# Depooling with the context rows scaled on VectorE and W1 split beside it, and integer mixing without GpSimd

## The chip, the cores and the metric

The kernel runs on one core of a Trainium2 chip. The metric is the device time of one execution in microseconds (us). A core has TensorE (matrix products), VectorE and ScalarE (elementwise work and reductions), GpSimd (the same, slower), SyncE (issues most transfers), and 16 DMA engines that move data between device memory and the on-chip SBUF. TensorE writes its products into PSUM. Each engine works through its own list of instructions in order; semaphores make one wait for another. In the profile the engines are PE (and PEld for its weight loads), DVE, ACT, POOL and SP.

## The reference, cut to what matters

Eight sequences of 224 rows of 512 go through a gated two-layer block. The change touches the first stage (depooling), the start of the second (ReLU network) and the middle of the last (a quantised gated network):

```python
# depooling; embeds = x (8,224,512), patch_embeds = ctx (8,750,1024)
h = rmsnorm(embeds, g_res) @ W_in.T + b_in            # embeds come layer-normed
h_patch = rmsnorm(patch_embeds, g_init)[..., :512]
s[t] = a * s[t-1] + bcoef * h_patch[t]                # scan over the patches
x = x + tanh(g_xattn) * (s[plug] + h)                 # plug: running count of patch ends - 1
# ReLU network
h = relu(norm(x) @ W1 + b1); x = x + tanh(g_ffn) * (h @ W2 + b2)
# ... queries, attention over ctx, output norm ...
# quantised network: gate and up are rounded to 16-bit whole numbers times one scale
inner = qdq(silu(qdq(gate))) * qdq(up)                # "mixing": a product of whole numbers
out = x + tanh(g) * (qdq(inner) @ w_down.T)
```

The scan has one constant factor, so the kernel replaces it by a product with a small matrix of powers exp(-dt * distance), built from `plug`.

## The kernel before, in words

All large products are done three times in fp32r halves: a value is split into a high part (a copy into fp32r, on ScalarE) and a low part (value minus high part), and `three` (lines 118 to 122) issues high x high, high x low, low x high. These are lines L120, L121, L122 of the trace.

**Depooling** (`phase_depool`, from line 129). The 1792 rows are four chunks of 448, a chunk is four tiles of 112 rows, two sequences of 224. For a chunk: statistics of x (`norm`, L345, L350, L352); the reciprocal root on GpSimd (`rstd`, L235 to L247); the normalisation on VectorE (L358); transposes on TensorE (L477); high part on ScalarE (`y_high`, L295), low part on VectorE (`y_low`, L376). For the patch matrix: equality tests (`equal`, L399), a count on TensorE (L487), `patch` (L407 to L413), `distance` (L367, L371), Exp and high part on ScalarE (`matrix`, L305, L309), low part (`m_low`, L387). For the context: squares with row sums on ScalarE (L288), the product with g_init on GpSimd (L256, tile `u32`, which is the weights' landing tile), the row scale on GpSimd (L258 to L264), high part (`u_high`, L301) and low part (`u_low`, L382). TensorE then does for each tile 12 products with the weights, two with the bias row (L508, L509) and three or six with the matrix, and VectorE's `close` (L393) adds the gated sum to x. The order of each engine is written out by hand; chunk c+1 is prepared between the four closes of chunk c. SyncE stores x1 chunk by chunk and waits for the last store before the phase ends with a barrier of all engines.

**ReLU network** (`phase_relu_ffn`). It loads x1's first chunk back, b1, b2, then W1 and W2 in eight parts of 1 MB, two in flight (L546, L652, L653, L662). ScalarE copies each part (L712), VectorE takes the low part (L775); between the first and the second stands the normalising of the first chunk (L565 to L579, L593, L599). VectorE enters the loop over the 16 blocks of 128 hidden units (L791, L793) only after all eight low parts.

**Mixing** (`phase_mix_down`). For twelve tiles of 128 x 1792: ScalarE scales up (L1980) and gate (L1981) and adds MAGIC = 1.5 * 2^23, which rounds to a whole number; GpSimd takes MAGIC from up again (L1965); VectorE takes it from gate and multiplies (L2006), then takes the maximum of the tile (L2009). W_down's four slabs are copied on ScalarE (L1984) and their low parts taken on GpSimd (L1968). After the twelfth maximum the scale of the product is known, and 14 row blocks are rounded (L1989, L1994, L2018) and multiplied with W_down.

## Time and profile before

The runs took 2851.17 us at the median (2848.41 to 2854.47, three runs). The profiled execution took 2855.63 us, of which the span from the first to the last instruction is 2853.5.

| stretch, us from the start | what it is | length | PE busy | DVE busy | ACT busy | POOL busy | clock |
|---|---|---|---|---|---|---|---|
| 0 to 46.22 | depooling up to the first close | 46.22 | 13.82 | 34.05 | 19.23 | 14.68 | 0.76 |
| 46.22 to 101.89 | first close of chunks 0, 1, 2 | 55.67 | 48.65 | 48.71 | 21.57 | 20.99 | 0.90, 0.94 |
| 101.89 to 143.01 | tail, to the last close | 41.12 | 36.47 | 21.52 | 6.30 | 8.95 | 0.96 |
| 143.01 to 189.05 | to the first down product of the ReLU network | 46.04 | 10.15 | 26.49 | 18.07 | 7.87 | 0.58 |
| 189.05 to 2657.38 | ReLU network, queries, attention, output, projections | 2468.33 | 2360.53 | 1490.12 | 1172.87 | 418.20 | 0.98 |
| 2657.38 to 2732.58 | mixing, to the first product with W_down | 75.20 | 1.43 | 65.74 | 49.40 | 46.10 | 0.50 |
| 2732.58 to 2853.5 | product with W_down | 120.92 | 117.05 | 33.38 | 39.79 | 0.00 | 0.98 |

Busy times are us of work of an engine in the stretch. The clock is the share of its full 2.4 GHz that TensorE was granted, on average; 0.50 is 1.2 GHz. TensorE's busy time is modelled at the ends of its instructions. The page's chain of waits gives TensorE for nearly the whole span, line L120, L121, L122 first.

### The profile page before, as it was taken

To read this page: it belongs to the slowest core of one execution; us is meant where nothing else is said; L and a number is where in the kernel's file an instruction comes from. 1 tells how busy PE (TensorE), PEld (TensorE's weight loads), DVE (VectorE), ACT (ScalarE), POOL (GpSimd) and SP (SyncE) were. 2 spreads that over 40 slices of the span, in tenths; PEclk is the share of its full clock that TensorE was granted. 3 is DMA by queue.
4 is the path that set the end of the run, shared out by engine and by line. 5 is a ranking of instruction groups with operands and counts; after the bars stand their busy time and mean duration, and the time that the engine had idled before them with its cause. 6 is when DMAs were issued, how large, how long until landed. Compare 5 with 4: busy or idle time off the path is not lost. (4 is left out here: it accounts for less than half of the span.)

```text
span 2853.5 us, 46381 instructions
## 1 busy us (share of the span) xinstructions
PE 2588.1 (91%) x16298; PEld 2386.3 (84%) x16298; DVE 1720.0 (60%) x2707; ACT 1327.2 (47%) x2294; POOL 516.8 (18%) x767
## 2 busy tenths in 40 slices
PE   5849999698999999999999999999999777999279
PEld 3548888587999999999999999999999766989157
DVE  7656665434666666666675666666666555257842
ACT  3221111223555555555554555555555435358732
POOL 3211011000111111111211211111111255001600
PEclk8969999899999999999999999999999888999689
DMA  5261222235222223222223222222222062112411
GB/s 134 78 187 58 80 90 74 91 117 178 76 77 82 71 73 108 78 74 78 81 72 103 77 77 74 82 79 72 72 76 77 6 189 71 29 61 87 162 37 52
DMA packets 174621, 245.34 MB, mean 86 GB/s; under 512 B 10795, under 2 KB 139819, under 8 KB 174484
## 3 DMA queue, kind: packets, MB, share of 16 engines
q1 hardware_dynamic: 173332, 236.21, 28.1%
q10 hardware_dynamic: 1152, 7.34, 0.6%
q8 instruction: 81, 1.33, 0.2%
q14 instruction: 56, 0.46, 0.1%
HBM read 197.37 MB, written 46.14 MB: 85 GB/s over the span
## 5 line engine op out<-in xcount | busy, mean ns | idle before, releaser
L120 PE MATMUL psum<-p_wh,p_ch 128*125 128x256 f32 x1536 | 442.7, 288 | 0.9 <-DVE p_kt L1274 0.9
L121 PE MATMUL psum<-p_wl,p_ch 128*125 128x256 f32 x1536 | 431.7, 281 | 0.0
L122 PE MATMUL psum<-p_wh,p_cl 128*125 128x256 f32 x1536 | 431.7, 281 | 0.0
L120 PE MATMUL psum<-p_ch,p_wh 128*128 128x374 f32 (+1 forms) x1024 | 344.3, 336 | 11.4 <-DVE p_cl L1265 11.4
L1221 ACT ACTIVATE p_p<-psum,p_negm 112x751 f32<-112x751 f32 x256 | 225.0, 884 | 256.5 <-DVE p_negm L1293 256.5
L122 PE MATMUL psum<-p_ch,p_wl 128*128 128x374 f32 (+1 forms) x1024 | 343.9, 336 | 0.0
L121 PE MATMUL psum<-p_cl,p_wh 128*128 128x374 f32 (+1 forms) x1024 | 342.6, 335 | 0.0
L1274 DVE TENSOR_TENSOR p_kt<-psum,p_kt 64x376 fp32r<-64x376 f32 (+1 forms) x256 | 140.1, 547 | 262.1 <-ACT p_kt L1204 260.2
L1164 POOL TENSOR_TENSOR p_hold<-p_rinv 112x1 f32<-112x1 f32 x256 | 49.8, 195 | 1343.0 <-DVE p_rinv L1300 1343.0
L120 PEld LDWEIGHTS psum<-p_wh,p_ch 128*125 128x125 f32 x1536 | 285.4, 186 | 1.1 <-DVE p_kt L1274 1.1
L121 PEld LDWEIGHTS psum<-p_wl,p_ch 128*125 128x125 f32 x1536 | 285.9, 186 | 0.0
L122 PEld LDWEIGHTS psum<-p_wh,p_cl 128*125 128x125 f32 x1536 | 285.3, 186 | 0.0
L1265 DVE TENSOR_TENSOR p_cl<-kv_land,p_ch 128x752 fp32r<-128x752 f32 x256 | 236.9, 938 | 14.0 <-ACT p_ch L1193 9.1
L1305 DVE TENSOR_TENSOR p_pl<-psum,p_ph 125x448 fp32r<-125x448 f32 (+1 forms) x384 | 227.3, 619 | 19.3 <-ACT p_ph L1229 16.0
L1165 POOL TENSOR_SCALAR p_p<-p_p,p_rinv 112x751 f32<-112x751 f32 x256 | 234.4, 915 | 0.0
L1293 DVE TENSOR_REDUCE p_negm<-psum 112x1 f32<-112x751 f32 x256 | 227.5, 928 | 9.4 <-PE psum L1388 6.9
L1204 ACT ACTIVATE p_kt<-psum 64x376 fp32r<-64x376 f32 (+1 forms) x256 | 122.7, 479 | 232.6 <-PE psum L122 231.1
L1193 ACT ACTIVATE p_ch<-kv_land 128x752 fp32r<-128x752 f32 x256 | 208.3, 831 | 3.1 <-DMA kv_land<-in_ctx_t 3.0
L1401 PE MATMUL psum<-all_ident,p_p 112*125 112x112 f32 (+1 forms) x1536 | 203.8, 269 | 4.4 <-POOL p_p L1165 4.3
L120 PEld LDWEIGHTS psum<-p_ch,p_wh 128*128 128x128 f32 x1024 | 193.2, 189 | 11.7 <-issue 11.7
L1229 ACT ACTIVATE p_ph<-psum 125x448 fp32r<-125x448 f32 (+1 forms) x384 | 195.9, 545 | 14.5 <-PE psum L1401 5.4
L121 PEld LDWEIGHTS psum<-p_cl,p_wh 128*128 128x128 f32 x1024 | 193.2, 189 | 0.0
(262 smaller groups left out, 5921.4 us busy)
## 6 DMA issues: line engine op xcount, KB each, us to landing
kv_land<-in_ctx_t SPq DMA_DIRECT2D x256, 376.0 KB, 3.4
p_q<-scratch_qT SPq DMA_DIRECT2D x64, 224.0 KB, 3.7
p_wq<-in_w_q SPq DMA_DIRECT2D x24, 384.0 KB, 3.6
scratch_wdq<-p_wt SPq DMA_DIRECT2D x24, 384.0 KB, 2.6
p_xt<-scratch_x SPq DMA_DIRECT2D x10, 896.0 KB, 5.9
kv_wland<-in_wkv SPq DMA_DIRECT2D x8, 1024.0 KB, 10.8
p_ctxn<-in_ctx SPq DMA_DIRECT2D x8, 896.0 KB, 8.2
scratch_x<-p_xt SPq DMA_DIRECT2D x8, 896.0 KB, 4.8
```

What stands on the lines that cost most here:

```text
L120: nc.tensor.matmul(out, a_hi, b_hi, start=first, stop=False)
L121: nc.tensor.matmul(out, a_hi, b_lo, start=False, stop=False)
L122: return nc.tensor.matmul(out, a_lo, b_hi, start=False, stop=last)
L1165: nc.gpsimd.tensor_scalar(p[:, n % 4, 0:MK], p[:, n % 4, 0:MK], rinv[:, n % 4:n % 4 + 1], 1.0, ALU.mult, ALU.mult).then_inc(norm_done, 1)
L1193: nc.scalar.activation(ch[:, j // 4, 2 * (j % 4):2 * (j % 4) + 2, :], land[:, j % 4], ACT.Copy).then_inc(c_hi, 1)
L1221: nc.scalar.activation(p[:, n % 4, 0:MK], psum[0:TT, 2 * i:2 * i + 2, :].rearrange("p a n -> p (a n)")[:, 0:MK], ACT.Exp, bias=negm[:, n % ...
L1229: nc.scalar.activation(ph[0:rows, (3 * h + c) % 4, :], psum[0:rows, 4 + c % 2, 0:2 * S], ACT.Copy).then_inc(at_hi, 1)
L1265: v.tensor_tensor(cl[at], land[:, j % 4], f(ch[at]), ALU.subtract).then_inc(c_lo, 1)
L1274: ins = v.tensor_tensor(kt_[DH:P, 1 - par, 2 * j + e, t0:t1], bank[DH * e:DH * (e + 1), 0:t1 - t0], f(kt_[0:DH, 1 - par, 2 * j + e, t0:t1] ...
L1293: v.tensor_reduce(negm[:, n % 4:n % 4 + 1], psum[0:TT, 2 * i:2 * i + 2, :].rearrange("p a n -> p (a n)")[:, 0:MK], AX.X, ALU.max, negate=T ...
L1305: v.tensor_tensor(pl[0:rows, (3 * h + c) % 4, :], psum[0:rows, 4 + c % 2, 0:2 * S], f(ph[0:rows, (3 * h + c) % 4, :]), ALU.subtract).then_ ...
L1401: ins = nc.tensor.transpose(psum[0:rows, 4 + c % 2, at:at + TT], p[:, (2 * h + i) % 4, r0:r0 + rows], ident[0:TT, 0:TT])
```

## The change

- **Depooling, who does what.** The product with g_init (`ctx_scale`) goes from GpSimd to VectorE in every chunk and gets a tile of its own. The normalisation goes from VectorE to ScalarE, as x * rs - mean * rs; GpSimd works out that second term in two more small operations. The equality tests become one operation for each patch block and sequence, on bf16 row numbers. The weights W_in are scaled inside ScalarE's copy and split in four pieces. GpSimd keeps the reciprocal roots and the row scales. The identity and the row numbers are built on VectorE.
- **The bias** is a 113th row of u, beside a row of ones in the matrix, instead of two products for each tile; four small DMAs on ScalarE's queue put it there.
- **W1** is loaded in four quarters during the depooling; its high part is taken by ScalarE (`w1_high`), its low part by VectorE (`w1_low`). x1's first chunk is loaded back there too, x1 is stored tile by tile, and the ReLU phase waits for these stores just before it loads the second chunk. y's and u's parts have one buffer instead of two.
- **ReLU network**: only W2 is loaded and split ahead of the loop, after the first chunk's normalising.
- **Mixing**: ScalarE writes its scaled tiles as int32 (which rounds), VectorE multiplies two int32 tiles and takes the low parts of W_down; GpSimd does nothing.

```diff
+def whole(ap):
+
+    return ap.bitcast(I32)
...
+                def next_ctx(c):
+                    sp.wait_ge(u_scaled, NT * c)
+                    sp.wait_ge(ssq_ready, NT * c)
...
+                    for n in range(NT):
+                        sp.wait_ge(x_new, NT * c + n + 1)
+                        sp.dma_start(rows("x1", c, n), xs[c % RX][:, n, :]).then_inc(x_out, 16)
+                        if c + RX < NC:
+                            sp.wait_ge(x_out, 16 * (NT * c + n + 1))
+                            sp.dma_start(xs[c % RX][:, n, :], rows("x", c + RX, n)).then_inc(x_in[c % RX], 16)
+                        if n == 0 and c + 2 < NC:
+                            next_ctx(c + 2)
+                        if n == 1 and c + 1 < NC:
+                            load_w1(c + 1)
+                    if c == 2:
+                        sp.wait_ge(x_out, 16 * NT * (c + 1))
+                        sp.dma_start(xring[:, 0], d["x1"][0:CH, :].rearrange("(n p) d -> p n d", p=TT)).then_inc(x1_in, 16)
 
...
                 rstd(0)
-                pool.wait_ge(const_in, 48)
-                pool.wait_ge(w_lo, 1)
-                for c in range(NC):
-                    rows(c)
+                row_scale(0, 0, 2)
+                rstd(1)
+                row_scale(0, 2, NT)
+                pool.wait_ge(w_lo, KD)
+                pool.wait_ge(rsc_ready, 2)
+                g.memset(f(mh[1][96:P]), 1.0).then_inc(m_set, 1)
+                g.memset(f(ml[1][96:P]), 0.0).then_inc(m_set, 1)
+                pool.wait_ge(m_set, 4)
+                for c in range(1, NC):
+                    row_scale(c, 0, NT)
...
+                for c in range(NC - 1):
+                    normalise(c + 1, 0)
+                    normalise(c + 1, 1)
+                    square(c + 1, 0)
+                    square(c + 1, 1)
+                    square(c + 1, 2)
+                    y_high(c + 1, 0)
+                    square(c + 1, 3)
+
+                    w1_high(c)
+                    y_high(c + 1, 1)
+                    normalise(c + 1, 2)
+                    u_high(c + 1, 0)
+                    u_high(c + 1, 1)
+
+                    matrix(c + 1)
+                    normalise(c + 1, 3)
+                    y_high(c + 1, 2)
+
+                    y_high(c + 1, 3)
+                    u_high(c + 1, 2)
+                    u_high(c + 1, 3)
+                w1_high(NC - 1)
...
-                                        idxT[:, k, 2 * q:2 * q + 2].unsqueeze(2).broadcast_to([JP, 2, S]), ALU.is_equal
-                                        ).then_inc(eq_ready, 1)
+                        for b in range(2):
+                            v.tensor_scalar(eq[:, k, b, :], tf16[0:JP, :], idxT[:, k, 2 * q + b:2 * q + b + 1], None,
+                                            ALU.is_equal).then_inc(eq_ready, 1)
...
+                def ctx_scale(c, n):
+
+                    dve.wait_ge(const_in, 48)
+                    dve.wait_ge(ctx_in[n // 2], 16 * c + 16)
+                    if c:
+                        dve.wait_ge(u_split, NT * (c - 1) + n + 1)
+                    v.tensor_tensor(u32[:, n, :], ctxn[:, n, 0:D], gin_b[:, :], ALU.mult).then_inc(u_scaled, 1)
...
+                for k in range(KD):
+                    dve.wait_ge(w_hi, k + 1)
+                    v.scalar_tensor_tensor(out=wl[:, k, :], in0=wland[:, k, :], scalar=gres[:, k:k + 1], in1=f(wh[:, k, :]),
+                                           op0=ALU.mult, op1=ALU.subtract).then_inc(w_lo, 1)
+                y_low(0, 0)
+                y_low(0, 1)
                 dve.wait_ge(b_hi, 1)
                 v.tensor_tensor(bl[:, :], brow[:, :], f(bh[:, :]), ALU.subtract).then_inc(b_lo, 1)
-                for n in range(NT):
-                    y_low(0, n)
+                u_low(0, 0)
+                u_low(0, 1)
+                dve.wait_ge(m_set, 2)
+                m_low(0)
+                norm(1)
+                ctx_scale(0, 2)
+                ctx_scale(0, 3)
+                y_low(0, 2)
+                y_low(0, 3)
                 equal(1)
-                m_low(0)
-                following = norm(1)
-                next(following)
-                for n in range(NT):
-                    u_low(0, n)
+                u_low(0, 2)
+                u_low(0, 3)
...
                 for c in range(NC):
+                    more = c + 1 < NC
                     close(c, 0)
-                    if c + 1 < NC:
-                        next(following)
+                    if more:
                         patch(c + 1)
                         distance(c + 1)
-                    for n in range(NT):
-                        if n:
-                            close(c, n)
-                        if c + 1 < NC:
-                            if n == 0:
-                                m_low(c + 1)
-                            y_low(c + 1, n)
-                            u_low(c + 1, n)
-                        if c + 2 < NC:
-                            if n == 1:
-                                equal(c + 2)
-                            if n == 2:
-                                following = norm(c + 2)
-                                next(following)
+                        y_low(c + 1, 0)
+                        for n in range(NT):
+                            ctx_scale(c + 1, n)
+
+                    close(c, 1)
+                    if more:
+                        y_low(c + 1, 1)
+                    w1_low(c)
+                    if more:
+                        u_low(c + 1, 0)
+                        u_low(c + 1, 1)
+
+                    close(c, 2)
+                    if more:
+                        m_low(c + 1)
+                        y_low(c + 1, 2)
+                    if c + 2 < NC:
+                        norm(c + 2)
+
+                    close(c, 3)
+                    if more:
+                        y_low(c + 1, 3)
+                        u_low(c + 1, 2)
+                        u_low(c + 1, 3)
+                    if c + 2 < NC:
+                        equal(c + 2)
...
                         pe.wait_ge(u_split, c * NT + 2 * (n // 2) + n % 2 + 1)
 
                         for g in range(n % 2 + 1):
-                            ins = three(nc, out, mh[:, par, g, cols], ml[:, par, g, cols],
-                                        uh[:, par, 2 * (n // 2) + g, :], ul[:, par, 2 * (n // 2) + g, :],
-                                        False, g == n % 2)
+                            k = TT + 1 if g == 0 else TT
...
-                    if j < NW // 2:
-                        src = d["w1"][:, P * IW * j:P * IW * (j + 1)]
-                    else:
-                        i = P * IW * (j - NW // 2)
-                        src = d["w2"][i:i + P * IW, :]
                     if j >= 2:
                         sp.wait_ge(w_in[j - 2], 16)
-                    sp.dma_start(part(raw, j), src.rearrange("(k p) n -> p k n", p=P)).then_inc(w_in[j], 16)
+                    src = d["w2"][P * IW * j:P * IW * (j + 1), :]
...
-                for j in range(NI1):
-                    ut = u[:, j % RU, :]
-                    pool.wait_ge(u_scaled, j + 1)
-                    nc.gpsimd.tensor_scalar(ut, ut, -MAGIC, 1.0, ALU.add, ALU.mult).then_inc(u_whole, 1)
-                    if 4 <= j < 4 + WS:
-                        pool.wait_ge(w_hi, j - 3)
-                        nc.gpsimd.tensor_tensor(part(wl, j - 4), part(wraw, j - 4), f(part(wh, j - 4)), ALU.subtract
-                                                ).then_inc(w_lo, 1)
-
...
-                    nc.scalar.activation(ut, ut, ACT.Copy, bias=MAGIC, scale=iu[:, :]).then_inc(u_scaled, 1)
-                    nc.scalar.activation(g_[:, t, :], g_[:, t, :], ACT.Copy, bias=MAGIC, scale=i2[:, :]).then_inc(g_scaled, 1)
-                    if 3 <= j < 3 + WS:
-                        act.wait_ge(w_in[j - 3], 16)
-                        nc.scalar.activation(part(wh, j - 3), part(wraw, j - 3), ACT.Copy).then_inc(w_hi, 1)
+                    nc.scalar.activation(whole(g_[:, t, :]), g_[:, t, :], ACT.Copy, scale=i2[:, :]).then_inc(g_whole, 1)
+                    nc.scalar.activation(whole(ut), ut, ACT.Copy, scale=iu[:, :]).then_inc(u_whole, 1)
+                    if j < WS:
...
+                    dve.wait_ge(g_whole, j + 1)
                     dve.wait_ge(u_whole, j + 1)
-                    v.scalar_tensor_tensor(out=g_[:, t, :], in0=g_[:, t, :], scalar=-MAGIC, in1=u[:, j % RU, :],
-                                           op0=ALU.add, op1=ALU.mult).then_inc(mixed, 1)
+                    v.tensor_tensor(g_[:, t, :], whole(g_[:, t, :]), whole(u[:, j % RU, :]), ALU.mult).then_inc(mixed, 1)
                     dve.wait_ge(mixed, j + 1)
                     v.tensor_reduce(omax[:, t:t + 1], g_[:, t, :], AX.X, ALU.max, apply_absolute_value=True
                                     ).then_inc(o_max, 1)
+                    if j < WS:
+                        dve.wait_ge(w_hi, j + 1)
```

How the instructions move, at three places. First, VectorE in the depooling, from the close of a chunk's tile 0 on (L393, now L448); p_xt or w_x is x, p_y the normalised rows, p_u the scaled context. Before:

```order
L393 SCALAR_TENSOR_TENSOR p_xt<-psum,all_tg,p_xt 112x512
L358 TENSOR_SCALAR p_y<-p_xt,p_mv,p_rs 112x512 x4
L407 TENSOR_SCALAR p_mark<-psum 128x448
L411 SCALAR_TENSOR_TENSOR p_plug<-p_mark,p_zrow 128x224 x2
L413 TENSOR_SCALAR p_plug<-p_plug 128x448
L367 TENSOR_SCALAR p_dist<-p_plug,p_scol 112x448 x2
L371 SCALAR_TENSOR_TENSOR p_dist<-p_dist 112x896
L387 TENSOR_TENSOR p_ml<-p_far,p_mh 112x896
L376 TENSOR_TENSOR p_yl<-psum,p_yh 128x4x112
L382 SCALAR_TENSOR_TENSOR p_ul<-p_wland,p_rsc,p_uh 112x512
L393 SCALAR_TENSOR_TENSOR p_xt<-psum,all_tg,p_xt 112x512
L376 TENSOR_TENSOR p_yl<-psum,p_yh 128x4x112
```

and now:

```order
L448 SCALAR_TENSOR_TENSOR w_x<-psum,all_tg,w_x 112x512
L464 TENSOR_SCALAR p_mark<-psum 128x448
L468 SCALAR_TENSOR_TENSOR p_plug<-p_mark,p_zrow 128x224 x2
L470 TENSOR_SCALAR p_plug<-p_plug 128x448
L423 TENSOR_SCALAR p_dist<-p_plug,p_scol 112x448 x2
L426 SCALAR_TENSOR_TENSOR p_dist<-p_dist 112x896
L432 TENSOR_TENSOR p_yl<-psum,p_yh 128x4x112
L483 TENSOR_TENSOR p_u<-p_ctxn,p_gin_b 112x512 x4
L448 SCALAR_TENSOR_TENSOR w_x<-psum,all_tg,w_x 112x512
L432 TENSOR_TENSOR p_yl<-psum,p_yh 128x4x112
L475 TENSOR_TENSOR w_l<-w_l_raw,w_h 128x4x512
L437 SCALAR_TENSOR_TENSOR p_ul<-p_u,p_rsc,p_uh 112x512 x2
```

The four normalisations (L358) have gone to ScalarE; the context products (L483) and W1's low part (w_l) have come in. The equality tests, a few rows further down, now stand behind the fourth close. Second, SyncE at the start of the ReLU phase (p_b and p_b2b are the biases). Before:

```order
L649 UNCONDITIONAL_BRANCH
L546 DMA p_xt<-scratch_x 112x4x512
L652 DMA p_b<-in_b_cols 128x16
L653 DMA p_b2b<-in_b 112x512
L662 DMA p_w1l_raw<-in_w 128x4x512 x4
L662 DMA p_w2l_raw<-in_w 128x4x512 x4
L546 DMA p_xt<-scratch_x 112x4x512
L668 DMA p_wq<-in_w_q 128x768
```

and now:

```order
L755 UNCONDITIONAL_BRANCH
L757 DMA p_b<-in_b_cols 128x16
L758 DMA p_b2b<-in_b 112x512
L763 DMA p_w2l_raw<-in_w 128x4x512 x4
L657 DMA w_x<-scratch_x 112x4x512
L770 DMA p_wq<-in_w_q 128x768
```

x1's chunk and W1's four parts are gone from there. Third, VectorE in the mixing (p_gate is the tile that is multiplied in place, all_y_all is up). Before:

```order
L1699 TENSOR_SCALAR p6b_su<-p6b_um_all 128x1
L1702 RECIPROCAL p6b_iu<-p6b_su 128x1
L2001 TENSOR_TENSOR p6b_su<-p6b_su,p6b_s 128x1
L2006 SCALAR_TENSOR_TENSOR p_gate<-p_gate,all_y_all 128x1792
L2009 TENSOR_REDUCE p6b_omax<-p_gate 128x1
```

and now:

```order
L1798 TENSOR_SCALAR p6b_su<-p6b_um_all 128x1
L1801 RECIPROCAL p6b_iu<-p6b_su 128x1
L2089 TENSOR_TENSOR p6b_su<-p6b_su,p6b_s 128x1
L2094 TENSOR_TENSOR p_gate<-p_gate,all_y_all 128x1792
L2096 TENSOR_REDUCE p6b_omax<-p_gate 128x1
L2100 TENSOR_TENSOR p6b_wl<-p6b_wl_raw,p6b_wh 128x1536
```

The product changes its form, and a low part of W_down (L2100) follows each of the first four maxima. On GpSimd all sixteen operations of this stretch are gone.

## Rows read from the trace of the kernel before

**Rows 1.** Windows: length, then busy us of PE, PEld, DVE, ACT, POOL, clock, DMA, GB/s.

```profile
46.22:73.92 27.70, 24.59 (x99) 15.54 (x98) 24.36 (x40) 9.67 (x17) 10.40 (x14) 0.90 0.27 70
73.92:101.89 27.97, 24.06 (x101) 15.05 (x98) 24.35 (x40) 11.90 (x20) 10.59 (x15) 0.94 0.46 132
101.89:143.01 41.12, 36.47 (x147) 23.98 (x147) 21.52 (x29) 6.30 (x10) 8.95 (x13) 0.96 0.14 43
143.01:189.05 46.04, 10.15 (x40) 8.51 (x41) 26.49 (x31) 18.07 (x14) 7.87 (x6) 0.58 0.82 256
```

**Rows 2.** Timeline of VectorE, second chunk's preparation: start, length, operation, count, idle before.

```profile
48.04 5.74 DVE L358 TENSOR_SCALAR p_y<-p_xt,p_mv,p_rs 112x512 f32<-112x512 f32 x4 [1.08 <-POOL p_rs L247]
53.71 0.61 DVE L407 TENSOR_SCALAR p_mark<-psum 128x448 f32<-128x448 f32 x1
...
55.96 0.81 DVE L367 TENSOR_SCALAR p_dist<-p_plug,p_scol 112x448 f32<-112x448 f32 x2
...
59.96 1.09 DVE L387 TENSOR_TENSOR p_ml<-p_far,p_mh 112x896 fp32r<-112x896 f32 x1 [2.06 <-ACT p_mh L309]
...
62.16 0.74 DVE L393 SCALAR_TENSOR_TENSOR p_xt<-psum,all_tg,p_xt 112x512 f32<-112x512 f32 x1
62.83 0.61 DVE L376 TENSOR_TENSOR p_yl<-psum,p_yh 128x448 fp32r<-128x448 f32 x1
63.36 0.74 DVE L382 SCALAR_TENSOR_TENSOR p_ul<-p_wland,p_rsc,p_uh 112x512 fp32r<-112x512 f32 x1
64.02 3.29 DVE L399 TENSOR_TENSOR p_eq<-p_tf,p_idxT 125x448 bf16<-125x448 f32 x6
...
69.08 2.46 DVE L345 BATCH_NORM_STATS2 p_stats<-p_xt 112x6 f32<-112x512 f32 x4
```

**Rows 3.** Timeline of VectorE, head of the depooling.

```profile
6.33 0.26 DVE L336 CAST p_tf<-p_ti 128x224 f32<-128x224 int32 x1
6.52 0.15 DVE L337 CAST p_scol<-p_si 128x2 f32<-128x2 int32 x1
...
22.76 2.28 DVE L430 TENSOR_TENSOR p_wl<-p_wland,p_wh 128x2048 fp32r<-128x2048 f32 x1
```

**Rows 4.** Timeline of GpSimd, reciprocal roots and context products.

```profile
72.24 1.01 POOL L235 TENSOR_TENSOR p_rs<-p_ve,p_nhalf 112x4 f32<-112x4 f32 x1 [16.75 <-DVE p_ve L352]
73.33 0.73 POOL L235 TENSOR_TENSOR p_rr<-p_rs 112x4 f32<-112x4 f32 x1
...
75.93 5.54 POOL L256 TENSOR_TENSOR p_wland<-p_ctxn,p_gin_b 112x512 f32<-112x512 f32 x4
```

**Rows 5.** Timeline of TensorE, start of the tail.

```profile
105.50 0.60 PE L477 MATMUL psum<-all_ident,p_y 112*128 112x112 f32 x4 [4.36 <-DVE p_y L358]
...
107.29 0.63 PE L121 MATMUL psum<-p_wl,p_yh 128*112 128x512 f32 x1
...
110.37 0.49 PE L508 MATMUL psum<-p_bh,p_one_row 1*112 1x512 f32 x1
...
111.02 0.49 PE L120 MATMUL psum<-p_uh,p_mh 112*112 112x512 f32 x1
```

**Rows 6.** Timelines, start of the ReLU phase, and landing of W2's parts.

```profile
148.93 0.30 SPq L546 DMA_DIRECT2D p_xt<-scratch_x  x1
...
155.35 2.47 DVE L565 BATCH_NORM_STATS2 p_stats<-p_xt 112x6 f32<-112x512 f32 x4 [12.34 <-DMA p_xt<-scratch_x]
...
183.73 1.91 ACT L712 ACTIVATE p_w2h<-p_w2l_raw 128x2048 fp32r<-128x2048 f32 x1 [3.81 <-DMA p_w2l_raw<-in_w]
...
187.88 0.39 DVE L791 CAST p_hh<-p_hf 128x448 fp32r<-128x448 f32 x1
...
DMA to landing us min/median/max: 6.5/7.0/8.8
```

**Rows 7.** Timeline of VectorE, mixing.

```profile
2657.44 0.17 DVE L1690 TENSOR_REDUCE p6b_gm_top<-p_g2max 128x1 f32<-128x12 f32 x1 [0.92 <-PEq L90]
...
2664.19 2.02 DVE L2006 SCALAR_TENSOR_TENSOR p_gate<-p_gate,all_y_all 128x1792 f32<-128x1792 f32 x1 [3.70 <-POOL all_y_all L1965]
...
2680.14 4.86 DVE L2006 SCALAR_TENSOR_TENSOR p_gate<-p_gate,all_y_all 128x1792 f32<-128x1792 f32 x1
...
2723.60 2.02 DVE L2009 TENSOR_REDUCE p6b_omax<-p_gate 128x1 f32<-128x1792 f32 x1
```

474 lines of the change are left out of this document (248 added, 226 removed).

## Prediction

> **What bounds the kernel now.** I read the chain of waits first: it is TensorE for nearly the whole span, so only stretches in which TensorE stands idle or waits can give much. The table by stretch [rows 1] finds them. The depooling takes 143.01 us: a head of 46.22, two chunks of 27.70 and 27.97 in which VectorE is busy 24.4 of 28, and a tail of 41.12. The next 46.04 us, up to the first down product of the ReLU network, have TensorE busy 10.15. From 189.05 to 2657.38 the table of stretches has it busy 96% of the time, and the diff leaves that part alone. Third, the timeline of the mixing at 2657 us: TensorE does almost nothing for 75 us. The gates of the change lie in these three places.
>
> In a depooling chunk VectorE runs without a hole but for two waits [rows 2]. Four normalisations take 5.74 us because GpSimd multiplies the context rows by g_init at the same time, 5.54 us for four [rows 4]; a wait of 2.06 us for ScalarE's matrix stands before the row of p_ml, and 1.08 before the normalisations. TensorE waits for VectorE: 4.36 us before the transposes at 105.50 [rows 5].
>
> **Part 1, a depooling chunk.** Prices are start-to-start times on VectorE [rows 2]: close 0.67, low part of y 0.53, low part of u 0.66, patch 2.25 (53.71 to 55.96), distance 1.94 (55.96 to 57.90, where the 2.06 of idle begin), low part of the matrix 1.0, statistics 3.0. The normalisations leave for ScalarE: -5.74. The equality tests change from six of 448 elements (3.21 us) to twelve of 224 in bf16. No row has that form. Below: 0.17 each, the length of a statistics tail of a few elements, 2.0 us in all; above: 0.40 each, a 448-element scalar operation (the two before 56.81), 4.9 in all. I take the nearest, the cast of 224 elements that made way after 0.19 (6.33 to 6.52) [rows 3]: 2.3 us. Added: the four context multiplications, two fp32 inputs of 512 like the low part of u, 0.66 each, 2.6; and a quarter of W1's low part, 2.2 (the 128x2048 row) [rows 3]. The sum: close 2.7, patch 2.25, distance 1.94, y 2.1, context 2.6, u 2.6, matrix 1.0, statistics 3.0, equality 2.3, W1 2.2, together 22.7.
>
> What is late next: the equality tests for chunk c+2 now end the VectorE turn, and the count on TensorE is queued behind them. VectorE does one close (0.67) and then waits for a count of 1.3 and its signals: 0.9. Period 23.6. ScalarE's turn is 2.4 of normalisation, 4.7 of squares, 1.8 and 2.5 of high parts, 1.95 of matrix, 1.9 of W1: 15.3, and placed against VectorE's turn each product is ready 0.4 to 4 us before it is wanted, the first y_high with the least to spare. TensorE needs 66 products of 0.23, the count and the transposes: 18.3, below 23.6. Thus two chunks take 23.4 (the first count is already done, but the second chunk's context lands some 0.7 late) and 23.6 instead of 55.67: **-8.7**. Bounds: 0 if the operations with two fp32 inputs come dearer or ScalarE comes late, and the period stays at 28; -11 at the lower equality price.
>
> **Part 2, the head.** The old order starts the context only after the weights' low part, which begins at 22.76 [rows 3], and the products of the first tile wait for u. The new one squares and multiplies two context rows at once, scales the weights inside ScalarE's copy and takes the weights' low part piece by piece. Walking VectorE's new order with the prices above: constants and index chain to 7.5, statistics and equality to 13.4, two context rows, two memsets and patch and distance to 20.6, weights' low parts to 23.2, y, bias, u, matrix to 27.2, statistics of chunk 1 to 30.2. Then the last wait changes hands: the scales of context rows 2 and 3 stand behind rstd(1) on GpSimd, eight small operations, of which six took 3.69 (72.24 to 75.93) [rows 4], so 4.3, then four more, 2.0, two copies on ScalarE and the low parts: first close at 38.5 instead of 46.22: **-7.7**. Bounds: -3 (memsets, bias DMAs and copies all late) and -11 (no stall behind rstd(1)).
>
> **Part 3, the tail.** It is TensorE's from the last count on. Before: the count is done early, the transposes start 3.6 us after the close at 101.89. Now they start 1.4 after it: -2.2. Seven tiles lose two bias products each, 0.65 a tile (110.37 to 111.02) [rows 5]: -4.6; the bias rides as row 113 of a product that is there anyway. The phase no longer ends by waiting for its last x1 store: 143.01 to 148.93, 5.9 us [rows 1, 6], shrinks to the 0.92 that VectorE stands idle at a phase's change at 2657.44 [rows 7]: -5.0. **-11.8.** W1's last low part lies before the last two closes, beside TensorE's products. If TensorE drops to 1.2 GHz after the new wait, as it does at 107.29 where a product takes 0.63 against 0.49 at 110.37 (granted clock of the stretch 0.96) [rows 1, 5], this gives back 2; after the same kind of wait the old tail had that too.
>
> **Part 4, the start of the ReLU network.** Before: SyncE's first load at 148.93, statistics only at 155.35 when x1 has landed, then W1 and W2 by turns, the last piece copied at 183.73, VectorE in the loop at 187.88, 38.95 after the start [rows 6]. Now x1 and W1 are in place. VectorE: statistics 3.3, reciprocal root 1.2, then an estimated 6.8 for four normalisations (1.9) and two rounds of transposes, high and low parts: 11.3. ScalarE is through its copies of y at 10.7 and copies W2's four parts, 1.9 each (183.73) [rows 6]; VectorE follows with 2.2 each, from 12.6: 21.4, in the loop at 21.7. The DMAs must keep pace: a W2 part landed 6.5 to 8.8 us after its issue with two in flight, so the last at 15 to 18.5; it hides up to 16.3, and beyond that costs one for one. **-17.2**, bounds -13 and -19.
>
> **Part 5, the mixing.** From 2664.19 to the last maximum's end at 2725.62 VectorE needs 61.4 us. Alone a product and a maximum take 2.02 each, 4.0 with overlap, 47.9 for twelve; beside GpSimd's weights operation one product took 4.86 [rows 7]. The twelve roundings on GpSimd are gone (ScalarE writes whole numbers), the low parts of W_down come to VectorE: four of 1536 elements; 896 take 1.09 and 2048 take 2.28 [rows 2, 3], so 1.75, less overlap 1.68, 6.7. New stretch 54.6: **-6.9**. The first product starts as before, since ScalarE's first two copies end as before. No row has a product of two int32 inputs nor a copy that writes int32. Nearest: the int32 to fp32 cast at 6.33, no dearer than fp32 work of its length: I take nothing. Bounds: +24 if each product takes double (2.02 x 12), and -1 below, since a product that writes the same bytes has no reason to be shorter.
>
> In the Trainium skill, "SBUF — State Buffer", section "Who interferes with whom", a VectorE operation with two SBUF inputs, or in a two-port mode, and a GpSimd operation lock each other out. The trace agrees for the long ones (5.74 against 5.54, 4.86) and also for a tiny one, 0.73 us at 73.33 against 0.20 for its like [rows 4]. The rule also speaks against the change: rstd and the row scales stay on GpSimd, now beside more two-input work, and at 0.5 us apiece their twelve operations would come 6 us later in each chunk. Their slack in my placing is about 4, so 2 a chunk would be lost, 4 in two chunks, and the sum would be 48.
>
> "VectorE: DVE Perf Modes", section "The perf-mode tier table", gives a bf16 scalar operation four elements a cycle but a product of two fp32 tensors one. Its figures make the twelve tests an estimated 2.4 us, beside my 2.3.
>
> **Sum.** 7.7 + 8.7 + 11.8 + 17.2 + 6.9 = 52.3. The profiled execution has a span of 2853.5 and a time of 2855.63; it becomes 2801.2 and 2803.3. The median of the runs, 2851.17, lies 4.5 lower: 2798.9.
>
> **Rivals.** (A) The forecast, 2799, with its own range 2791 to 2809: 67%.
> (B) VectorE's turn in the depooling does not shrink: GpSimd's chain of scales, or ScalarE's y_high, comes late and VectorE waits. For it: 0.4 us to spare at the first y_high, and 0.73 for a 0.20 operation. Against: 3.4 us of old waits and 5.7 of contention go. Parts 1 and 2 lose 13: 2812. 14%.
> (C) Whole numbers are dear: VectorE's int32 product takes double; +24: 2823. For it only that no row shows one. 5%.
> (D) Better: the head has no stall and the equality tests and loads come at their lower ends: 2788. 7%.
> (E) TensorE at 1.2 GHz through the depooling: 66 products of 0.43 and the rest make 33 us a chunk, 9 more than VectorE; four chunks +38: 2837. For it: granted clocks of 0.90 and 0.94 in the two chunks [rows 1] and a TensorE that still idles 5 us in each; against: it idled 4.4 before and lost only these tenths. 2%.
> (F) Slower than before: the mixing with int32 becomes bound by conversion. Place: the twelve products and maxima. It decides when a product costs 52.3/12 = 4.4 us more, 6.4 in all, three times the fp32 price; at four times, +73: 2872. Nothing in the rows points to it. 4%. Short of that, other mishaps that leave no more than 0.2%: 1%.
>
> Range 2786 to 2819: it leaves C, E, F and the far ends out. A measurement of this kernel tells about 0.2% from no change. Faster 0.95 (A to E), same 0.01, slower 0.04 (F).
>
> **What would show it.** Closes of tile 0 at about 38.5, 62, 85.5; close of the last tile ending near 120; VectorE entering the ReLU loop near 142; no GpSimd row in the mixing, products of 2.0 and first TensorE product 6.9 us earlier against its phase start. Wrong if a close-to-close period is over 26, if a wait for p_rsc or p_yh exceeds 3 us on VectorE in each chunk, if int32 products are longer than 2.1, or if W2's last part lands more than 18.5 after the phase starts.

## The result and the profile after

The changed kernel took 2801.26 us at the median (2800.20 to 2804.51, 4 runs) against 2852.82 of the kernel before (2848.41 to 2856.14, 4 runs): a ratio of 0.9822, 95% interval 0.9805 to 0.9839. The forecast was 2799.0, with a range of 2786 to 2819. The profiled execution has a span of 2799.7 and a time of 2801.46, against 2853.5 and 2855.63.

The table of stretches of the changed kernel, with the cuts at the same events as in [rows 1]: first close, first close of chunk 1, of chunk 2, end of the last close, first down product of the ReLU network. Columns as there.

```profile
0.00:39.20 39.20, 13.87 (x49) 8.68 (x49) 34.57 (x90) 18.80 (x31) 13.25 (x34) 0.94 0.73 195
39.20:61.61 22.41, 19.60 (x82) 14.68 (x82) 22.20 (x47) 14.66 (x22) 6.60 (x9) 0.87 0.72 214
61.61:85.89 24.28, 19.80 (x88) 14.36 (x88) 22.30 (x47) 15.41 (x23) 7.39 (x13) 0.93 0.66 203
85.89:118.28 32.39, 31.46 (x139) 23.15 (x139) 22.36 (x31) 17.21 (x24) 3.15 (x8) 0.95 0.36 111
118.28:143.81 25.53, 9.94 (x41) 8.30 (x41) 18.17 (x26) 10.65 (x10) 6.11 (x6) 0.67 0.79 234
```

A period is the time from the first close of one chunk (the close of its tile 0) to that of the next. VectorE is busy 22.20 of 22.41 us in the first period: it is the bound of the chunks, as before, but of a shorter turn. In the second it is busy 22.30 of 24.28. ScalarE's share has gone from 35 and 43% to 65 and 63%. In the tail TensorE is busy 31.46 of 32.39.

VectorE's timeline in the second period (start, length, operation, count, idle before):

```profile
61.61 0.74 DVE L448 SCALAR_TENSOR_TENSOR p_xt<-psum,all_tg,p_xt 112x512 f32<-112x512 f32 x1
64.12 0.62 DVE L464 TENSOR_SCALAR p_mark<-psum 128x448 f32<-128x448 f32 x1 [1.77 <-PE psum L602]
64.78 1.14 DVE L468 TENSOR_TENSOR_SCAN p_plug<-p_mark,p_zrow 128x224 f32<-128x224 f32 x2
65.96 0.39 DVE L470 TENSOR_SCALAR p_plug<-p_plug 128x448 f32<-128x448 f32 x1
...
68.78 2.49 DVE L483 TENSOR_TENSOR p_u<-p_ctxn,p_gin_b 112x512 f32<-112x512 f32 x4
...
72.38 2.28 DVE L475 TENSOR_TENSOR w_l<-w_l_raw,w_h 128x2048 fp32r<-128x2048 f32 x1
...
83.60 2.37 DVE L457 TENSOR_SCALAR p_eq<-p_tf,p_idxT 125x224 bf16<-125x224 bf16 x12
85.89 0.74 DVE L448 SCALAR_TENSOR_TENSOR w_x<-psum,all_tg,w_x 112x512 f32<-112x512 f32 x1
```

From start to start, as the prediction priced them, the twelve equality tests take 2.29 (2.3 was summed, 2.4 estimated beside it), the context products 2.41 (2.6), W1's low part 2.20 (2.2). The one wait left is that for the count, 1.77, where 0.9 had been reckoned. The 5.74 of [rows 2] are gone. The count itself, in the kernel before (first row) and now (second row):

```profile
73.41 1.31 PE L487 MATMUL psum<-p_eq,p_ones 125*128 125x448 bf16 x6
...
61.75 2.34 PE L602 MATMUL psum<-p_eq,p_ones 125*128 125x448 bf16 x6 [2.94 <-DVE p_eq L457]
```

The same six products take 1.31 us right behind others, at a granted clock of 1.00 (73.4 to 74.7), and 2.34 after 2.94 us of idle, at 0.54 (61.7 to 64.1), which is the lower level, 1.2 GHz, for nearly all of that stretch.

Start of the ReLU network: SyncE's first load, ScalarE's copies of W2, VectorE's entry into the loop.

```profile
119.73 0.36 SPq L757 DMA_DIRECT2D p_b<-in_b_cols  x1
...
134.52 1.92 ACT L816 ACTIVATE p_w2h<-p_w2l_raw 128x2048 fp32r<-128x2048 f32 x1 [1.09 <-DMA p_w2l_raw<-in_w]
138.48 1.91 ACT L816 ACTIVATE p_w2h<-p_w2l_raw 128x2048 fp32r<-128x2048 f32 x1 [2.04 <-DMA p_w2l_raw<-in_w]
...
142.63 0.39 DVE L891 CAST p_hh<-p_hf 128x448 fp32r<-128x448 f32 x1
```

From 119.73 to 142.63 it is 22.90 us, where [rows 6] has 38.95. The last two parts of W2 come late and hold ScalarE up for 3.1 us (1.09 and 2.04).

VectorE in the mixing:

```profile
2611.32 0.17 DVE L1789 TENSOR_REDUCE p6b_gm_top<-p_g2max 128x1 f32<-128x12 f32 x1 [0.92 <-PEq L90]
...
2617.93 2.02 DVE L2094 TENSOR_TENSOR p_gate<-p_gate,all_y_all 128x1792 f32<-128x1792 int32 x1 [3.61 <-ACT all_y_all L2069]
...
2672.55 0.17 DVE L1789 TENSOR_REDUCE p6b_om_top<-p6b_omax 128x1 f32<-128x12 f32 x1
```

An int32 product takes 2.02 us, what the fp32 one took [rows 7], and none takes 4.86 any more.

The ledger, span against span, in us:

| part | forecast | profile | from |
|---|---|---|---|
| head, to the first close | -7.7 | -7.0 | 46.22 to 39.20 |
| two chunks | -8.7 | -9.0 | 55.67 to 22.41 + 24.28 = 46.69 |
| tail, from chunk 2's first close to SyncE's first load of the next phase | -11.8 | -13.2 | 47.04 to 33.84 |
| from there into the ReLU loop | -17.2 | -16.1 | 38.95 to 22.90 |
| loop entry to the mixing's start | 0 | -0.9 | 2469.56 to 2468.69 |
| mixing, to the row behind the last maximum | -6.9 | -7.0 | 68.21 to 61.23 |
| the rest | 0 | -0.7 | 127.85 to 127.15 |
| sum | -52.3 | -53.8 | |

### The profile page after: what moved, and what is told of

The parts are those of the page before. It is cut to its first block and busy times, and to the rows that moved or that the text cites. A ratio compares the mean times of both kernels' runs of the same rounds, so it can differ in the third digit from the quotient of the medians.

```text
span 2799.7 us, 46384 instructions
## 1 busy us (share of the span) xinstructions
PE 2573.4 (92%) x16266; PEld 2385.8 (85%) x16266; DVE 1703.4 (61%) x2745; ACT 1337.9 (48%) x2313; POOL 454.2 (16%) x745
## 5 line engine op out<-in xcount | busy, mean ns | idle before, releaser
L132 PE MATMUL psum<-p_wl,p_ch 128*125 128x256 f32 x1536 | 431.8, 281 | 0.0
L132 PE MATMUL psum<-p_cl,p_wh 128*128 128x374 f32 (+1 forms) x1024 | 342.8, 335 | 0.0
L132 PEld LDWEIGHTS psum<-p_wl,p_ch 128*125 128x125 f32 x1536 | 286.0, 186 | 0.0
L1404 DVE TENSOR_TENSOR p_pl<-psum,p_ph 125x448 fp32r<-125x448 f32 (+1 forms) x384 | 227.3, 619 | 19.6 <-ACT p_ph L1328 16.3
L132 PEld LDWEIGHTS psum<-p_cl,p_wh 128*128 128x128 f32 x1024 | 193.2, 189 | 0.0
```

Source lines behind the costliest of these rows:

```text
L132: nc.tensor.matmul(out, a_hi, b_lo, start=False, stop=False)
L1404: v.tensor_tensor(pl[0:rows, (3 * h + c) % 4, :], psum[0:rows, 4 + c % 2, 0:2 * S], f(ph[0:rows, (3 * h + c) % 4, :]), ALU.subtract).then_ ...
```

## The experiments

Medians are of 5 runs where not said otherwise. Since whole times of one kernel lie 4 to 11 us apart from execution to execution (2800.20 to 2804.51 for the changed kernel, 2799.53 to 2810.20 for the first one below), a reading of a few us rests on the stretch that the edit touches, not on the time.

**Context products back on GpSimd** for chunks 1 to 3, the part of the change that its name tells.

```diff
-                        for n in range(NT):
-                            ctx_scale(c + 1, n)          # VectorE
...
+                    for n in range(NT):                  # GpSimd, ahead of row_scale(c)
...
+                        g.tensor_tensor(u32[:, n, :], ctxn[:, n, 0:D], gin_b[:, :], ALU.mult)
```

> The changed kernel with one thing put back: in chunks 1 to 3 GpSimd multiplies the context rows by g_init (four products of 112x512 ahead of the row scales), in chunk 0 still VectorE. Theory 1, the two engines hold each other up: VectorE saves its 2.48 us a chunk, but GpSimd's four products take 5.5 us as they did before, and VectorE's scalar operations beside them stretch by about 4; the close-to-close period goes from 22.4 and 24.3 to about 25 to 26 and the time to 2804 to 2808. Theory 2, only the length of the work counts: VectorE's turn is 2.48 shorter, both periods fall by up to 2.4, time about 2796. Theory 3, VectorE is not what sets the period any more: 2801, no change.

Measured: 2804.41 us; first closes at 39.19, 62.15 and 86.14, so 46.95 for the two chunks instead of 46.69. VectorE's timeline behind the closes of 39.19 and 62.15, and GpSimd's beside the second:

```profile
40.49 3.20 DVE L472 TENSOR_TENSOR_SCAN p_plug<-p_mark,p_zrow 128x224 f32<-128x224 f32 x2
43.73 1.29 DVE L474 TENSOR_SCALAR p_plug<-p_plug 128x448 f32<-128x448 f32 x1
...
65.34 2.29 DVE L472 TENSOR_TENSOR_SCAN p_plug<-p_mark,p_zrow 128x224 f32<-128x224 f32 x2
67.67 1.31 DVE L474 TENSOR_SCALAR p_plug<-p_plug 128x448 f32<-128x448 f32 x1
...
63.06 5.66 POOL L301 TENSOR_TENSOR p_u<-p_ctxn,p_gin_b 112x512 f32<-112x512 f32 x4
```

The two scans take 3.20 and then 2.29 instead of 1.14, the next operation 1.29 and 1.31 instead of 0.39: 2.96 and 2.07 us are lost, where VectorE saves 2.4 in each turn. The first period becomes 0.55 longer, the second 0.29 shorter. Theory 1's mechanism is there and theory 2 falls, but the price was half to three quarters of the 4 that theory 1 took. The place of the g_init product is worth 0.3 us in two chunks. The Trainium skill, "SBUF — State Buffer", section "Who interferes with whom", says that a VectorE operation with two inputs in SBUF and a GpSimd operation that reads SBUF contend for a port pair that only one of them can have at a time. The trace agrees: the scans, which read two tiles, take 2.29 beside GpSimd's products and 1.14 without them.

**Normalisation back on VectorE** (one run).

```diff
+                        for n in range(NT):
+                            normalise(c + 1, n)          # VectorE, behind close(c, 0)
```

> The changed kernel with one thing put back: VectorE, not ScalarE, normalises the rows of chunks 1 to 3, in one row at the start of its turn behind the first close, with GpSimd idle there. Theory 1, only length counts: four normalisations of 0.48, each period 1.9 us longer. Theory 2, they fall into the wait for the count (1.77 and 1.86 us) that the changed order has at this place, and cost at most 0.5 a period; then the move to ScalarE brought nothing by itself, and what it was worth before was the contention with GpSimd's context products (5.74 instead of 1.9). Theory 3, the rows contend with GpSimd's reciprocal roots: over 3 a period.

Measured: 2803.18 us. Periods of 24.25 and 24.58, so +1.84 and +0.30. In the second period the four normalisations end at 66.36, 0.7 us after the count, whose products run from 63.58 to 65.66:

```profile
63.44 0.74 DVE L456 SCALAR_TENSOR_TENSOR p_xt<-psum,all_tg,p_xt 112x512 f32<-112x512 f32 x1
64.44 1.92 DVE L445 TENSOR_SCALAR p_y<-w_x,p_rs,p_nb 112x512 f32<-112x512 f32 x4 [0.26 <-POOL p_nb L277]
66.27 0.62 DVE L472 TENSOR_SCALAR p_mark<-psum 128x448 f32<-128x448 f32 x1
```

Each theory holds where its condition does: the full length in the first period, whose count is done long before, next to nothing in the second. The row takes 1.92 where [rows 2] has 5.74, and GpSimd is idle beside it, so 3.8 of the 5.74 were contention and not work. Of the 9.0 us that the change gains in two chunks, 8.7 remain with the products on GpSimd and 6.8 with the normalisation on VectorE: either move alone, with the rest of the change, takes most of it.

**Bias as two products for each tile.**

```diff
-                            k = TT + 1 if g == 0 else TT
...
+                        nc.tensor.matmul(out, one_row[:, :], bh[:, :], start=False, stop=False)
+                        nc.tensor.matmul(out, one_row[:, :], bl[:, :], start=False, stop=False)
```

> The changed kernel with the bias of the input projection as two products of one row for each tile again, and no row 113 and no small bias DMAs. Theory: only TensorE's tail feels it, seven tiles at 0.65 us: +4.6, time 2806, the last close 4 to 5 us later against the close of chunk 2's first tile; the two periods before do not move. Rival 1: TensorE's wait before each count also shrinks, because it arrives later at a count that waits for VectorE anyway, so 2806 as well but with TensorE's idle before the count 0.65 to 1.3 shorter. Rival 2: the four small DMAs on ScalarE's queue cost something in the head (1.64 us of ScalarE before the copy of the third y), and leaving them out gives back 1 to 1.5: 2804.5.

Measured: 2809.13 us; first closes at 39.31, 61.72, 85.89, last close at 123.62 instead of 117.53: +6.1. The place of the theory is right, its size was short. Rival 2 falls: the first close is no earlier. Rival 1 is there, and larger: TensorE is idle 0.75 and 2.11 us ahead of the counts instead of 2.94 and 4.48, and behind the shorter idle the first of them takes 1.31 again, at a granted clock of 1.00. VectorE then waits 0.74 for it and not 1.77. Yet the second period is 24.17 instead of 24.28, for behind this wait stands another:

```profile
63.20 0.62 DVE L459 TENSOR_SCALAR p_mark<-psum 128x448 f32<-128x448 f32 x1 [0.74 <-PE psum L598]
...
68.24 0.63 DVE L427 TENSOR_TENSOR p_yl<-psum,p_yh 128x448 fp32r<-128x448 f32 x1 [0.83 <-ACT p_yh L325]
```

ScalarE's first copy of y is only 0.1 us behind the count in what it costs VectorE. The closes of the last three tiles, here and (second fence) in the changed kernel:

```profile
114.31 0.75 DVE L443 SCALAR_TENSOR_TENSOR w_x<-psum,all_tg,w_x 112x512 f32<-112x512 f32 x1 [4.24 <-PE psum L133]
...
118.61 0.75 DVE L443 SCALAR_TENSOR_TENSOR w_x<-psum,all_tg,w_x 112x512 f32<-112x512 f32 x1 [1.35 <-PE psum L133]
123.62 0.75 DVE L443 SCALAR_TENSOR_TENSOR w_x<-psum,all_tg,w_x 112x512 f32<-112x512 f32 x1 [4.26 <-PE psum L133]
```

```profile
109.91 0.75 DVE L448 SCALAR_TENSOR_TENSOR w_x<-psum,all_tg,w_x 112x512 f32<-112x512 f32 x1 [3.43 <-PE psum L133]
...
113.37 0.75 DVE L448 SCALAR_TENSOR_TENSOR w_x<-psum,all_tg,w_x 112x512 f32<-112x512 f32 x1 [0.51 <-PE psum L133]
117.53 0.75 DVE L448 SCALAR_TENSOR_TENSOR w_x<-psum,all_tg,w_x 112x512 f32<-112x512 f32 x1 [3.41 <-PE psum L133]
```

A tile takes 4.30 instead of 3.46 and 5.01 instead of 4.16: the pair costs 0.85 between closes, and seven of them 5.9. The prediction had read 0.65, from the start of the pair's first product to that of the product behind it. The kernel before shows what is missing, from the product ahead of a pair to the second one behind it:

```profile
98.06 0.40 PE L122 MATMUL psum<-p_wh,p_yl 128*112 128x512 f32 x1
...
99.35 0.39 PE L121 MATMUL psum<-p_ul,p_mh 112*112 112x512 f32 x1
```

Their starts are 1.29 apart. Without a pair it is two steps of 0.23 (91.64, 91.87, 92.10 in the changed kernel), 0.46, so the pair costs 0.83: all four steps around it last 0.32 to 0.33, also the one into it and the one after the product behind it.

**The old mixing.** The whole function as it was.

> The changed kernel with the whole old mixing and down projection put back (GpSimd rounds, W_down's low parts on GpSimd, fp32 products), the depooling and the start of the ReLU network as changed. Theory: the three parts of the gain add up, so this is +6.9 us: 2808, and from the first product to the last maximum 61.4 us again instead of 54.6. Rival: the stretch's gain is partly given back afterwards (W_down's last low part or the x3 rows arrive late now), and the time rises by less than 4: under 2805.

Measured: 2807.52 us. From the first row of the mixing to the one behind the last maximum it takes 2617.49 to 2685.70, 68.21 us, to the hundredth what the kernel before takes. The rest of the span is 127.0, where the changed kernel has 127.15, so nothing of the 7.0 is given back behind it: the rival falls, and this part adds up with the others.

**W_down's low parts on GpSimd** (one run).

```diff
-                        v.tensor_tensor(part(wl, j), part(wraw, j), f(part(wh, j)), ALU.subtract)
...
+                    nc.gpsimd.tensor_tensor(part(wl, j), part(wraw, j), f(part(wh, j)), ALU.subtract)
```

> The changed kernel with one thing of the mixing put back: W_down's four low parts on GpSimd, the integer products and ScalarE's copies as changed. Theory 1, a VectorE operation on two tensors and one of GpSimd hold each other up: each of the four low parts costs VectorE what it lasts (2.8 us, as 4.86 against 2.02 before), 11.4 in all against the 6.7 that they take on VectorE, so from the first product to the last maximum 59 us instead of 54.6. Theory 2, only the length of VectorE's own work counts: 48 us, 6.7 less. Theory 3, the maximum runs free beside GpSimd and a low part falls half on it: 54 to 55.

Measured: 2801.57 us; 2619.64 to 2672.38, 52.7 us instead of 54.6. All three theories miss. VectorE's products, and a low part on GpSimd beside the second of them:

```profile
2624.36 2.49 DVE L2100 TENSOR_TENSOR p_gate<-p_gate,all_y_all 128x1792 f32<-128x1792 int32 x1 [0.64 <-ACT all_y_all L2075]
...
2629.10 2.95 DVE L2100 TENSOR_TENSOR p_gate<-p_gate,all_y_all 128x1792 f32<-128x1792 int32 x1 [0.19 <-ACT all_y_all L2075]
...
2634.02 3.22 DVE L2100 TENSOR_TENSOR p_gate<-p_gate,all_y_all 128x1792 f32<-128x1792 int32 x1
...
2625.71 4.45 POOL L2063 TENSOR_TENSOR p6b_wl<-p6b_wl_raw,p6b_wh 128x1536 fp32r<-128x1536 f32 x1 [0.74 <-ACT p6b_wh L2078]
```

Four products are held, for 0.5 to 1.2 us each, 3.8 in all. Both traces show how. The product of 2629.10 ends at 2632.05, and its own 2.02 before that is 2630.03: it ran when the low part ended (2630.16). In the kernel before:

```profile
2679.68 3.44 POOL L1968 TENSOR_TENSOR p6b_wl<-p6b_wl_raw,p6b_wh 128x1536 fp32r<-128x1536 f32 x1
2683.09 3.45 POOL L1965 TENSOR_SCALAR all_y_all<-all_y_all 128x1792 f32<-128x1792 f32 x1
```

The product of 2680.14 [rows 7] ends at 2685.00, and 2.02 before that is 2682.98, again the end of the low part (2683.12). The rounding behind it takes 3.45 where the first of the stretch took 1.68: it had to wait for the product in turn. So each engine waits for the end of the other's operation, and what a product pays is what is left of the low part when it wants to start. In the old order a rounding ran first, the low part began 0.46 us ahead of the product, and 2.84 of it were left. With only low parts on GpSimd they begin as soon as the product before has ended, beside the maximum, and 0.5 to 1.2 are left. The roundings are what made the low parts dear, and two more products of the old order that met only roundings took 3.09. With them gone, moving the low parts to VectorE as well costs 1.9 us more than it saves.

**W1 in the ReLU phase again**, in eight parts by turns with W2 as before.

```diff
-                    w1_low(c)                             # and w1_high, load_w1
...
+        NW, IW = 8, 4                                     # ReLU phase: W1, then W2
...
+                    pe.wait_ge(w_lo, it // IW + 1)        # TensorE, ahead of every up product
```

> The changed kernel with W1 loaded and split at the start of the ReLU phase again, by turns ahead of W2 in eight parts with two loads in flight; x1's first chunk stays in place. Theory: the start of the ReLU network is bound by 8 MB of loads as before and VectorE enters the loop 38 to 39 us after the phase's start instead of 23.4, +15; the depooling gets 2.2 us of VectorE back in each of two chunk periods, and perhaps in the tail, -4.4 to -5: time about 2811 to 2812. Rival: most of the 17 us at that place came from x1 being there and the order of the splits, W1 little, +6 at most, and with the depooling's gain the time is about 2802 to 2803.

Measured: 2860.8 us (8 runs), slower than the kernel before, 1.003 (1.002 to 1.0041). Both theories fall on the time. At the start of the ReLU network the edit lies between them: the phase starts at 117.10 (first closes at 39.19, 60.29 and 83.16) and the loop is entered at 149.79, 32.7 us later instead of 22.9, so +9.8; counted from the kernel's start it is 7.2. But the attention, whose code is untouched, takes 50 us more. TensorE's waits (line, releaser, us in total, times, longest), there:

```profile
PE psum L1487 <- issue: 42.4, 8, 5.9
```

and the instruction queue's packets and MB:

```profile
q8 instruction: 128, 2.10, 0.3%
```

The changed kernel has `PE psum L1485 <- issue: 4.1, 2, 2.1` for the same place and this queue:

```profile
q8 instruction: 72, 1.18, 0.2%
```

Eight times the score products wait 5 us for nothing that the profile shows, while 56 blocks of 16 KB (2.10 MB in 128 packets) more of program are fetched. The next three runs are about that.

**32 waits more and nothing else** (one run). The semaphore of each has long been reached.

```diff
+                    pe.wait_ge(nm.tr_free, 1)             # in the ReLU network's up products
```

> The changed kernel with 32 waits more in TensorE's program of the ReLU network, each on a semaphore that has long been reached, so no work and no order changes. With W1 loaded late (32 waits more at the same place) the start of the ReLU loop came only 7.2 us later, but the attention took some 50 us more: TensorE stood idle eight times for 5.3 us ahead of the score products with no releaser in the profile, and the instruction queue moved 128 blocks instead of 72. Theory: that is the fetching of TensorE's own program, and depends on where the attention's loop lies in it. Then this kernel shows the same: idle of 40 to 50 us there, some 125 blocks, time 2845 to 2860. Rival: it came from the loads of W1 and W2, or from data placed elsewhere; then the time is 2800 to 2806 and the blocks about 72.

Measured: 2847.05 us. Loop entry at 140.97, no later than in the changed kernel, and 128 packets in the instruction queue. TensorE's waits there, and the first of them in its timeline:

```profile
PE psum L1486 <- issue: 41.1, 8, 5.7
...
759.98 0.76 PE L1486 MATMUL psum<-p_kt,p_qh 128*112 128x512 f32 x1 [4.99 <-issue]
```

The theory holds. No load, no data, no order was changed: 43 to 46 us come from the place of the attention in TensorE's program. The eight idle times stand before 759.98, 867.57, 1072.83, 1178.49, 1284.60, 1489.19, 1595.64 and 1701.42. The attention is a loop over groups around a loop of three passes, and eight is its number of jumps back, six of the inner loop and two of the outer; in the changed kernel only the two outer jumps show, with 2.0 and 2.1 us (1055.72 and 1454.61). And 56 blocks are seven for each of the eight. The body of the inner loop has 1554 instructions, a product counted as two, which at an estimated 256 to a block (the working is in the next expectation) is a little over six blocks: at the bad place, it seems, the whole body is fetched anew at each jump. That it then touches an eighth block would fit; no run shows it.

**288 more, in one block** (one run).

```diff
+                for _ in range(576):                      # two waits make one instruction
+                    pe.wait_ge(x1_in, 16)                 # start of the ReLU phase
```

> The changed kernel with 288 instructions more in TensorE's program, waits that have long been reached, in one block at the start of the ReLU phase where TensorE idles. Counted in TensorE's program, the attention's loop lies 32 instructions later than in the changed kernel in the two runs that stalled (W1 late, 32 waits more), 64 later with the bias products and 93 later in the kernel before, which did not. A block of the instruction queue is 16 KB, and with the 64 bytes of an instruction, as in the Trainium skill's page on trace analysis, that is an estimated 256 instructions. Theory, position within such a block decides: 288 = 256 + 32 stalls like 32, about 42 us idle and 128 blocks, time 2845 to 2852. Rival, 32 was peculiar in another way (the waits stood inside the loop of the ReLU network): no stall, 2801 to 2812.

Measured: 2872.63 us:

```profile
PE psum L1487 <- issue: 40.6, 8, 5.4
PE psum L698 <- issue: 33.8, 1, 33.8
```

There are 129 packets in the instruction queue. Position decides: shifts of 32 and of 288 stall, of 0, 64 (bias products) and 92 (before; the expectation says 93, a miscount) do not. 40.6 us are the stall; the time is 20 over the expected because TensorE stood idle for 33.8 us ahead of its first transposes, which the expectation took to be hidden, and the loop was entered at 166.86. The phase starts at 119.99 (SyncE's first load) and the transposes at 151.54, so the 288 waits took some 31.5 us, an estimated 0.11 each.

**W1 late with 8 waits instead of 32** (one run): `if it % IW == 0:` ahead of the wait.

> W1 loaded and split at the start of the ReLU network again, but with 8 waits more in TensorE's program instead of 32. Theory: the attention's idle of 42 us came from where its loop lies in TensorE's program, and this shift of 8 instructions leaves it as it is; then the edit shows its own price: the ReLU loop entered at 149 to 150 us instead of 142.6 to 144.8 and the time 2808 to 2812, so W1's part in the earlier start is 5 to 7 us. Rival: loading W1 late itself disturbs the attention; then 2850 or more, with the eight idle times there.

Measured: 2821.81 us. The eight idle times are gone (6.1 us in 2), the loop is entered at 151.55. The theory on the attention holds; the time is 10 over its range. The loop is entered 33.3 us after the phase's start (118.22), where the changed kernel's two profiles have 22.9 and 23.7. And the stretch from there to the mixing took 2479.9 us, where those two have 2468.7 and 2471.1 and the six other profiles at shift 0 2467.9 to 2476.5. Two more idle times, 3.3 us in all, show ahead of the second of the three products (L132); the rest is not settled. So W1's early loading is worth 9 to 10.4 of the 16 us at the ReLU start, and VectorE pays 2.2 to 2.7 for it in the two chunks (first closes of this kernel at 39.20, 60.81, 83.70). Net, the loop is entered 5.0 to 8.9 us earlier.

**The changed kernel again**, beside the next.

> The changed kernel as it is, once more, as the yardstick beside the others of this call. In the first four experiments the stretch from the entry of the ReLU loop to the mixing, whose code was the same in three of them, took 2472.0 to 2474.2 us against 2468.7 in the changed kernel's own profile. If that is the chip's or the execution's own scatter, this run shows a stretch between 2468 and 2474 and a median between 2800 and 2805, and the closes of tile 0 stand at 39.2, 61.6 and 85.9 within 0.3 us; if the experiments' edits caused it, the stretch is 2468.7 within 0.5 again.

Measured: 2804.32 us, stretch 2471.1, closes at 39.20, 61.62, 85.98: the chunks repeat, and the stretch is 2.4 longer without any edit, so scatter can make up most of what the first four experiments showed. Its last close came 1.4 us later than in the first profile, at a granted clock of 0.90 in the tail instead of 0.95: after the count seven products still run at the lower level, 0.63 us instead of 0.40 for most of them. Its last part of W2 held ScalarE up 3.96.

**Five edits.** The core of them:

```diff
                        norm(c + 2)
+                        equal(c + 2)                      # was at the end of the turn
...
+                row_scale(0, 2, NT)                       # GpSimd; was behind rstd(1)
                 rstd(1)
...
-                    if j >= 2:
-                        sp.wait_ge(w_in[j - 2], 16)       # W2's loads
...
+                w_down_low(0)                             # behind the last maximum
                 lo(0)
+                for j in range(1, WS):
+                    w_down_low(j)
```

> The changed kernel with five small edits, each at a wait that its profile shows, in stretches that do not touch. (1) The equality tests of chunk c+2 ahead of the last close instead of at the end of VectorE's turn: TensorE waited 2.94 and 4.48 us for them before its count and VectorE then 1.77 and 1.86 for the count; both periods fall by 1.7. (2) In the head the row scales of context rows 2 and 3 ahead of rstd(1) on GpSimd, and (3) the two memsets of the matrix's last rows on GpSimd: VectorE's wait of 2.38 goes, and 1.8 of work; first close at 36 instead of 39.2. (4) All four loads of W2 in flight: ScalarE's waits of 1.09 and 2.04 for the last two go, the ReLU loop starts 2 us earlier against its phase. (5) W_down's high parts after the mixing's copies on ScalarE, its low parts after the last maximum on VectorE, with TensorE waiting part by part: 4 x 1.66 = 6.7 us off the row of products, first product of TensorE 6 to 6.7 earlier against the phase's start. Sum 3.2 + 3.4 + 2 + 6.4 = 15: 2786. Rival: the moved parts only change places; the count then waits for its tile, the loads share the same bandwidth, and ScalarE's copies are as long as VectorE's work, so under 5 us: 2796 or more.

Measured: 2797.21 us, ratio to before 0.9805 (0.9792 to 0.9818) beside 0.9833 (0.9819 to 0.9846) of the changed kernel run beside it: 7.1 us faster, half of the 15. Edit 5 gave all it should: 61.23 us of mixing are 54.63. Edit 4 too: 20.5 us from the first statistics to the loop instead of 22.4 and 23.2. The depooling did not: the first close comes at 36.11, 3.1 earlier, the one of chunk 2 only 0.9 earlier, where 6.6 had been expected. VectorE behind the first close, and GpSimd ahead of it:

```profile
43.74 0.62 DVE L436 TENSOR_TENSOR p_yl<-psum,p_yh 128x448 fp32r<-128x448 f32 x1 [1.65 <-ACT p_yh L328]
...
37.69 0.20 POOL L264 TENSOR_TENSOR p_nb<-p_rs,p_mv 112x4 f32<-112x4 f32 x1
```

The reciprocal roots that were put behind the row scales now end at 38.2 instead of 35.5, and normalisation, transposes and copy hang on them: a wait traded for another.

**A sixth edit**, ScalarE's copy of the first y ahead of three squares.

```diff
                    square(c + 1, 0)
+                    y_high(c + 1, 0)
                    square(c + 1, 1)
                    square(c + 1, 2)
-                    y_high(c + 1, 0)
```

> The five edits and a sixth: on ScalarE the copy of the next chunk's first y goes ahead of three of the four squares, not behind three of them. With five edits the first close came 3.1 us earlier, but the close of chunk 2's first tile only 0.9, because VectorE then waited 1.65, 1.13 and 1.13 us for exactly this copy. Theory, ScalarE's order is the last wait there: these waits go, the closes of chunk 1's and chunk 2's first tile come at 59.7 and 82.2 instead of 61.4 and 85.0, the last close ends 2 to 3 us earlier, and the time is 2794 to 2795 beside 2797.2. Rival: the wait moves to GpSimd's reciprocal roots, whose row scales now come half a microsecond later, or to TensorE's transposes behind the count, and the closes stay within 0.5 of 61.4 and 85.0.

Measured: 2794.8 us, 0.9802 (0.9788 to 0.9815), the lowest median of all. The time is as expected, the reason isn't: the closes are at 61.23 and 84.66, where the rival had them. The three waits of 1.65, 1.13 and 1.13 went and others came:

```profile
46.25 0.75 DVE L452 SCALAR_TENSOR_TENSOR w_x<-psum,all_tg,w_x 112x512 f32<-112x512 f32 x1 [1.23 <-PE psum L133]
...
70.64 0.62 DVE L436 TENSOR_TENSOR p_yl<-psum,p_yh 128x448 fp32r<-128x448 f32 x1 [0.96 <-ACT p_yh L328]
```

The ranges of these two versions overlap (2795.99 to 2799.78 and 2791.43 to 2797.70), so they can't be told apart. Against the changed kernel (2800.20 to 2807.18 in nine runs) both are clear.

## Why the prediction was right

**Where the gates lie** held: 52.2 of the 53.8 us came in the three places named, and the attention between them moved by 0.9.

**Part 1, the chunks** (-8.7 forecast, -9.0): the turn of 22.7 was 22.4. The wait for the count was 1.8 instead of 0.9: TensorE starts it when the twelfth test is done, as reckoned, but its six products take 2.3 us and not 1.3, since TensorE comes to them out of idle and at the lower clock (the run with the bias products has it at 1.3 and full clock, behind 0.75 us of idle). That run also shows that the miss cost only 0.1: a count on time would have uncovered the wait for ScalarE's first y. The first context row of the second chunk was not late, for which 0.7 had been added. So the first period is 1.0 shorter than reckoned and the second 0.7 longer; that these cancel is luck.

**Part 2, the head** (-7.7, -7.0): the stall behind rstd(1) is there, 2.38 us on VectorE at 37.87. The 0.7 that is missing was lost at the start: the constants and the index chain took until 8.4 and not 7.5, and VectorE's walk stayed about 0.7 behind from there (statistics of chunk 1 done at 31.0 instead of 30.2). No run puts parts of the old head back, so what each of its edits gives is not shown.

**The lock** was weighed in the prediction at 6 us a chunk for twelve small operations on GpSimd. Those that are held most, in the first period:

```profile
58.06 0.73 POOL L261 TENSOR_TENSOR p_rr<-p_rs 112x4 f32<-112x4 f32 x1
58.88 1.25 POOL L261 TENSOR_TENSOR p_rr<-p_rr,p_mv 112x4 f32<-112x4 f32 x1
```

Alone such an operation takes 0.20. These two are held by 0.5 and 1.0, five others of the twelve by 0.1 to 0.3: some 2.6 us, not 6, and no operation of VectorE waits for it.

**Part 3, the tail** (-11.8, -13.2): four terms moved, in both directions. The transposes start 2.35 us after the close of 85.89 (88.24), 1.3 earlier than before and not 2.2, because of the slow count. The bias term was undersized, 4.6 for 5.9 to 6.1, because the price was read between the starts of products and not between closes. The barrier term was -5.0 forecast, and 5.92 became 1.45, -4.5; no run isolates it. And about 1.4 came that was not in the sum: the old tail began with seven products at the lower clock (granted 0.60 from 105.5 to 109.8), the new one did not (0.99 from 88.4 on), though its second profile did, at +1.4. The prediction compared the slow 0.63 at 107.29 with a bias product's 0.49; the same kind of product takes 0.39 at the full clock.

**Part 4, the ReLU start** (-17.2, -16.1): the last part of W2 is there 18.7 us after the phase's start (138.48 - 119.73). That is beyond the 18.5 which the prediction had named as a sign of being wrong, and the other profile of the same kernel has 19.5 (140.61 - 121.10). The price was small because the bound of 16.3 was a slip: VectorE wants the last high part at 19.2 (21.4 less 2.2), so a part that is there by 17.3 is hidden. Of the 1.4 beyond that, 1.2 shows. The loads set the end there, and not VectorE's walk, as the sum had it.

**Part 5, the mixing** (-6.9, -7.0): products of 2.02, so rivals C and F fall with that row. The sum there was 61.4 less 54.6, which is 6.8. The run with GpSimd's low parts shows that the stretch was not at its best.

**The other rivals.** B did not come in this kernel: in the chunks no wait of VectorE for p_yh or p_rsc shows, only the one for the count, and the head's 2.38 had been reckoned in part 2. But its chain was next in line, as the bias products and the five edits show (0.83 and 1.65 for p_yh). D fails on the head's stall. E: the granted clock was 0.87 to 0.95 over the stretches of the chunks and the tail and at the lower level for a part of each only (in the second period the 2.4 us of the count), not through the depooling. The sum was 1.5 us short of the spans' difference, and the median 2.3 above the forecast, both within the scatter of one kernel.

**What the prediction lacked** is a rival on the slower side that the runs showed to be real: the place of the attention in TensorE's program. The change shortened the program ahead of it by 92 instructions. Had it been 60 (32 after the changed kernel's place), the gain would have been about 5 us and not 52: the kernel with 32 waits more took 2847.05 against 2852.41. Nothing in the argument excluded that. If the place repeats every 256 instructions, as 32 and 288 suggest, the free shifts of 8 and 64 leave at most 55 places of 256 that stall, an estimated fifth or less; the chance of 0.95 for faster had no share for it, and there the prediction was lucky.

## What to carry to other kernels

Walk the engine that bounds a stretch through its new order at durations read from rows: the sum over VectorE's turn came within 0.3 us of the measured one, with five kinds of operation moved. Then ask of each gain which chain is next: edits at visible waits gave all they promised where the next chain was far (the mixing), and in the depooling 0.9 of 6.6 us, where it was near. Price an operation by the distance between the events that use it, not by its neighbours' starts. Look at what TensorE does ahead of short work: the count took 2.34 us after 2.94 of idle and 1.31 after 0.75. And if the instruction count of a loop engine changes ahead of a long hot loop, compare the instruction queue's packets and the "issue" waits of that engine before believing any story on the edit.

## What the runs showed of the hardware

- The place of a loop in TensorE's program cost 43 to 46 us of 2800: eight idle times of some 5 us, 40.6 to 42.4 in all against 4.1 in two, and 56 more fetched blocks of 16 KB, at shifts of 32 and 288 instructions, none of it at 0, 8, 64 and 92. The idle times stand at the loops' jumps back.
- 288 waits that had been reached took TensorE some 31.5 us, an estimated 0.11 each.
- Two products of one row in a chain of products of 112 to 128 rows cost 0.83 to 0.85 us together and not 0.65: the step into the pair and the one behind it are 0.1 longer too.
- A product of two int32 tiles of 128x1792 that writes fp32 takes 2.02 us, and ScalarE's scaled copy into int32 1.77, as their fp32 forms do.
- GpSimd's product of 112x512 holds VectorE's scans (1.14 to 2.29 and 3.20 for two) and scalar operations (0.39 to 1.31), while in the old mixing maxima beside GpSimd stayed at 2.02. Where a VectorE product met a GpSimd operation in the mixing, it ended 1.9 us after that operation did (2685.00 after 2683.12, 2632.05 after 2630.16).
- TensorE's six count products take 1.31 us at a granted clock of 1.00, right behind other products or after 0.75 us of idle, and 2.34 to 2.42 at 0.50 to 0.54, after 2.9 to 4.8 us of idle.
